# A two-layer graph network: second layer's edge weights in a PSUM bank, the last two tiles' messages staged in the key and value rows

### What does this kernel compute?

```python
# layer 0 (8 heads of 32): k, q, v are typed linear maps of x; Ratt, Rmsg by edge type
a = (kw * q_e).sum(-1) * pri[etype] / sqrt(D)
attn = softmax of a over the edges of one dst
h = typed_linear(segment_sum(mv * attn[..., None], dst), Wa, ntype, 3)
x = layernorm(x + h * alpha + x * (1.0 - alpha))
# layer 1 (16 relations)
all_msg = jnp.einsum('nf,rfo->rno', h, weight)
msg = all_msg[rel_type, src] * norm
all_gate = jnp.einsum('nf,rf->rn', h, gate_weight[..., 0])
gate = jax.nn.sigmoid(all_gate[rel_type, src])[:, None]
msg = msg * gate
agg = jax.ops.segment_sum(msg, dst, num_segments=n_nodes)
x = layernorm(x + relu(agg))
```

### What does the change do?

- **Edge weights.** Before the second layer VectorE copies all `norms` (128 x 416 floats) into bank 3 as `b_norms`, behind the copy of the node numbers, and `weigh_rows` reads the weights from there. Its instruction now has one input in SBUF and one in PSUM, and writes PSUM as before.
- **The last two tiles' messages.** `end_stage` is a view of `kv[:, 0]`, the key and value rows of the even tiles. It has room for all 16 relations of two tiles. `keep_end_message` writes there in place of `mstage`, without waits for `m_stored`; one wait for tile 24's aggregation stands before the first chunk. `store_end` stores in parts of 3, 2, 2 and 1 chunks instead of four parts of 2.

```diff
+        end_stage = kv[:NODES, 0, :, :].rearrange("p u c -> p (u c)")[:, 0:2 * RT * C].rearrange(
+            "p (k r c) -> p k r c", k=2, r=RT)
+        END_PARTS = ((0, 3), (3, 5), (5, 7), (7, 8))
...
+        b_norms = bank[3][:, 0:ROUNDS * U].rearrange("p (j u) -> p j u", j=ROUNDS)
...
-            store_messages(Round(sp, LAST, 0))
+            def store_end(f):
+                for b, (lo, hi) in enumerate(END_PARTS):
+                    sp.wait_ge(m_evac[(hi - 1) % 2], f.nth(MB, (hi - 1) // 2 + 1 + MB))
+                    sp.dma_start(mtab_n[bass.ds(f.tile * NODES, NODES), 2 * lo * C:2 * hi * C],
+                                 end_stage[:, f.par, 2 * lo:2 * hi, :].rearrange("p r c -> p (r c)")).then_inc(m_stored[b], 16)
+            store_end(Round(sp, LAST, 0))
             store_x1(Round(sp, LAST, 1))
-            store_messages(Round(sp, LAST, 1))
+            store_end(Round(sp, LAST, 1))
...
+            def keep_end_message(f, c):
+                if c == 0:
+                    act.wait_ge(gate_ready, f.done)
+                act.wait_ge(m_filled[c % 2], f.nth(MB, c // 2 + 1))
+                for k in range(2):
+                    q = 2 * c + k
+                    last = a(end_stage[:, f.par, q, :], b_m[c % 2][:NODES, k * C:(k + 1) * C],
+                             ACT.Copy, scale=gate[:NODES, f.par, q:q + 1])
+                last.then_inc(m_evac[c % 2], 1)
...
-            keep_message(o, 0)
+            act.wait_ge(agg_done, (ROUNDS - 1) * G)
+            keep_end_message(o, 0)
             keep_hT(f, 0)
-            keep_message(o, 1)
+            keep_end_message(o, 1)
...
             for c in range(CHUNKS):
-                keep_message(f, c)
+                keep_end_message(f, c)
...
-                w = norms[:, bass.ds(r.number, 1), u].rearrange("p j u -> p (j u)").unsqueeze(2).broadcast_to([P, GU, C])
+                w = b_norms[:, bass.ds(r.number, 1), u].rearrange("p j u -> p (j u)").unsqueeze(2).broadcast_to([P, GU, C])
...
             v.tensor_copy(b_iota, iota_n[:, :]).then_inc(const_ready, 1)
-            dve.wait_ge(const_ready, 2)
+            v.tensor_copy(b_norms, norms[:, :, :]).then_inc(const_ready, 1)
+            dve.wait_ge(const_ready, 3)
```

More of the change, by code:

```diff
@@ L1186, in _ @@
             o, f = Round(act, LAST, 0), Round(act, LAST, 1)
-            keep_message(o, 0)
+            act.wait_ge(agg_done, (ROUNDS - 1) * G)
+            keep_end_message(o, 0)
             keep_hT(f, 0)
-            keep_message(o, 1)
+            keep_end_message(o, 1)
             keep_hT(f, 1)
             residual(f)
-            keep_message(o, 2)
-            keep_message(o, 3)
+            keep_end_message(o, 2)
+            keep_end_message(o, 3)
             deviation(f)
-            keep_message(o, 4)
-            keep_message(o, 5)
+            keep_end_message(o, 4)
+            keep_end_message(o, 5)
             keep_x1T(f)
-            keep_message(o, 6)
-            keep_message(o, 7)
+            keep_end_message(o, 6)
+            keep_end_message(o, 7)
             gate_exps(f)
             for c in range(CHUNKS):
-                keep_message(f, c)
+                keep_end_message(f, c)
             def out_deviation(f):
```

### What does the profiler show before the change?

One profiled execution on the slowest core, in us unless ns is written; L12 is line 12 of the kernel. 1 busy time (PEld: TensorE's weight loads), 2 busy tenths in 40 slices (PEclk: granted clock), 3 DMA queues, 4 the chain that ended last, 5 costly groups with the idle time before them and its releaser, 6 DMA issues.

```text
span 1765.1 us, 20638 instructions
## 1 busy us (share of the span) xinstructions
PE 1235.6 (70%) x6342; PEld 1023.8 (58%) x6342; DVE 1126.1 (64%) x1759; ACT 607.8 (34%) x1199; POOL 941.0 (53%) x905
## 2 busy tenths in 40 slices
PE   5799999558999999999999999943333333333333
PEld 4688888547878787878787888732222222222221
DVE  4733446378777777777777778426666666666663
ACT  3222222314454545454545454522222121222221
POOL 1042000277565655555555564037777777777773
PEclk9899999869999999999999999975555555556555
DMA  6354446567676767777777776343333333333332
GB/s 145 121 145 135 132 133 226 179 181 216 209 233 214 235 213 227 221 229 219 224 228 221 233 211 220 85 122 105 107 105 105 107 106 107 106 108 105 106 109 58
DMA packets 103849, 286.53 MB, mean 162 GB/s; under 512 B 20805, under 2 KB 40409, under 8 KB 100661
## 3 DMA queue, kind: packets, MB, share of 16 engines
q0 software_dynamic: 56032, 169.34, 32.1%
q1 hardware_dynamic: 47774, 116.71, 21.8%
HBM read 189.33 MB, written 96.65 MB: 162 GB/s over the span
## 4 chain that ended last, share of the span: by engine, by line
PE 49%; POOL 26%; issue 12%; DMA 5%; DVE 5%; ACT 1%; SPq 1%; DVEq 0%; ACTq 0%; POOLq 0%
POOL kv L680 25%; PE banks L866 12%; PE banks L894 11%; PE banks L824 5%; PE banks L758 5%; PE banks L842 4%; DMA kv_table<-tstage 3%; PE banks L812 3%; PE banks L780 2%; PE banks L766 2%; PE banks L786 1%; POOL kv L666 1%; PE banks L834 1%; PE banks L858 1%; DMA x_all<-in_x 1%
## 5 line engine op out<-in xcount | busy, mean ns | idle before, releaser
L666 POOL DMA_INDIRECT kv<-kv_table,rows x416 | 457.9, 1101 | 295.9 <-PE banks L894 126.2
L680 POOL DMA_INDIRECT kv<-message_table,rows x416 | 445.8, 1072 | 202.2 <-issue 126.4
L983 PE MATMUL banks<-wr_r,onehot_r 128*121 128x512 f32 x416 | 193.3, 641 | 395.6 <-DVE wr_r L1585 395.6
L983 PEld LDWEIGHTS banks<-wr_r,onehot_r 128*121 128x121 f32 x416 | 125.0, 316 | 463.6 <-DVE wr_r L1585 313.0
L866 PE MATMUL banks<-wr_r,x1T_r 128*121 128x512 f32 x1248 | 323.2, 402 | 2.2 <-ACT mstage L1128 2.2
L1219 ACT ACTIVATE wr_r<-banks 128x1024 fp32r<-128x1024 f32 x104 | 106.4, 1023 | 416.6 <-DVE banks L1593 416.6
L866 PEld LDWEIGHTS banks<-wr_r,x1T_r 128*121 128x121 f32 x1248 | 216.7, 183 | 51.4 <-ACT mstage L1128 3.3
L1128 ACT ACTIVATE mstage<-banks,gate 121x256 f32<-121x256 f32 x416 | 171.1, 471 | 152.2 <-PE banks L866 134.5
L894 PE MATMUL banks<-kv,onehot_r 128*121 128x264 f32 x832 | 202.9, 393 | 0.0
L1593 DVE TENSOR_TENSOR banks<-kv,norms 128x1024 f32<-128x1024 f32 x104 | 128.0, 1230 | 91.4 <-DMA kv<-message_table,rows 91.4
L1585 DVE TENSOR_TENSOR wr_r<-banks,wr_r 128x1024 fp32r<-128x1024 f32 x104 | 127.2, 1223 | 86.1 <-ACT wr_r L1219 86.1
(11 more groups left out here) (141 smaller groups left out, 1490.5 us busy)
## 6 DMA issues: line engine op xcount, KB each, us to landing
message_table<-mstage SPq DMA_DIRECT2D x104, 484.0 KB
kv_table<-tstage SPq DMA_DIRECT2D x26, 1210.0 KB
kv<-kv_table,rows POOLq DMA_INDIRECT x416, 5.4
kv<-message_table,rows POOLq DMA_INDIRECT x416, 2.8
query_table<-qstage_r SPq DMA_DIRECT2D x26, 242.0 KB
qb_r<-query_table SPq DMA_DIRECT2D x26, 242.0 KB
kv<-in_Wr POOLq DMA_DIRECT2D x2, 2048.0 KB, 14.3
xb<-in_x SPq DMA_DIRECT2D x26, 121.0 KB
```

The source lines that it names most:

```text
L666: pool.indirect_dma_start(kv[:, n % 2, u, 0:2 * C], None, ktab, bass.IndirectOffsetOnAxis(ap=rows[:, 0, n, u:u + 1], axis=0)).then_inc(kv_ ...
L680: pool.indirect_dma_start(mrows[:, r.q, u, :], None, mtab, bass.IndirectOffsetOnAxis(ap=rows[:, 1, r.number, u:u + 1], axis=0)).then_inc(l ...
L983: last = mm(b_l[r.q][:NODES, 0:2 * C], onehot_r[:, r.par, u, :], rows_r[:, r.par, u, :, :].rearrange("p k c -> p (k c)"), start=(u == 0), ...
```

### What were the times without the change?

| | us |
|---|---|
| median of 3 runs | 1767.35 (1766.09 to 1767.82) |
| the profiled execution | 1766.86 |
| its span, from first to last instruction | 1765.1 |
| first gather of the second layer | 1169.9 |
| VectorE's last low part (line 1585) | 1746.30 |

### Faster or slower?

The edit saved 2.5% of the run time.

The changed kernel takes 1724.83 us (median of 4 runs, 1719.63 to 1726.1) against 1767.59 of before (4 runs, 1766.09 to 1771.12): ratio 0.975, 95% interval 0.9724 to 0.9775. The forecast was 1731 with a range of 1718 to 1743. A gather that takes longer than the usual 0.95 us is called held, and the time above 0.946 its hold. Lines of after are 11 higher than before on POOL and TensorE and 22 higher on VectorE and ScalarE's second layer.

The account below looks back on a forecast made before the run. The prediction took POOL's gathers in the second layer as the bound, passing to the VectorE-ScalarE-TensorE loop after the edit. From 1766.86 us it took 34.6 for the edge weights and 1.2 for the staging: 1731, range 1718 to 1743.

Parts of the forecast that it names:

- The bound and its cause: Second layer: POOL's gathers bound, and L1593's two SBUF inputs lengthen 98 of 416 gathers, 52.4 us in all.
- POOL's 20.0 us a tile: Second layer: with the lengthening gone, 16 gathers of 0.946 plus 0.304 us take 20.0 us a tile instead of 22.0.
- The bound passes to the loop and cashes only a part: Second layer: the VectorE-ScalarE-TensorE loop bounds after the edit, so the gain is 34.6 us of the 52.4.
- The loop's 20.8 us: Second layer: one tile without waits for rows takes 20.8 us through VectorE, ScalarE and TensorE, within 20.6 to 21.1.
- tiles closer together than 20.5: Second layer: a sign that the prediction is wrong, if tiles follow each other in less than 20.5 us.
- the 3.50 of the earlier trace rows: Second-layer loop: the step from one group's product to the next, taken as 3.50 us for third and fourth groups.
- nothing in the edit makes it busier: Second-layer loop: TensorE stays near half clock, so a group of eight matmuls keeps taking 3.77 us.
- The surcharge for PSUM read and written at once: L1593 reading and writing PSUM in one instruction: extra time taken as 0, bounded above by 1.07 us.
- The rival that ended slower: Each L1593 takes 2.3 us instead of 1.23 from reading and writing PSUM at once: 1812 us, chance 4%.
- TensorE's clock as a rival: Second layer: clock rises to 2.4 GHz, loop falls to 18.9 us, POOL's 20.0 bounds: 1713 us, chance 5%.
- The hidden copy: Before the second layer: copying the weights into the bank takes 0.6 us, hidden in VectorE's wait for rows, cost 0.
- Part 2's 1.2 us: End of the first layer: staging the last two tiles' messages without store waits gains 1.2 us, between 0.3 and 3.

Follow-up runs that it names:

- p1_weights: Kernel before with only the edge weights copied to PSUM bank 3 and read there, last two tiles' messages staged as before: 1723.76 us, ratio 0.9737 to 0.9769.
- onehot_sbuf: Changed kernel with the second layer's one-hot reading the node numbers from SBUF instead of PSUM: 1753.64 us, ratio to before 0.9908 to 0.9941.
- ahead: Changed kernel with each second-layer product issued on VectorE before the low part of the group before it: 1713.84 us, ratio to before 0.9680 to 0.9712.
- warm2: Changed kernel with 12 idle matmuls between each second-layer tile's first and second eight matmuls: 1713.79 us, ratio to before 0.9674 to 0.9707.
- p2_staging: Kernel before with only the last two tiles' messages staged in kv, edge weights left in SBUF: 1766.63 us, ratio 0.9983 to 1.0002.
- ahead_before: Kernel before with only VectorE's second-layer order changed, each product ahead of the previous group's low part: 1744.30 us, ratio 0.9845 to 0.9886.
- l0_onehot_psum: Changed kernel with the first layer's one-hot also reading the node numbers from PSUM bank 3: 1723.88 us, ratio to before 0.9725 to 0.9768.

### Why was the prediction right, and what it mis-sized?

- **The bound and its cause** (gathers held by L1593's second SBUF input, to the earlier trace rows): right, shown by p1_weights and, with the sign reversed, by onehot_sbuf. 52.4 us of lengthening were to go; 51.7 went. Gathers were forecast at 0.95 without exception; the five that the two short instructions of `finish` hold cost 0.7 us in all.
- **POOL's 20.0 us a tile**: right. 415 gathers took 519.6 us from 1169.14 to 1688.71, 1.252 each.
- **The bound passes to the loop and cashes only a part**: right. The loop was the wait that ended last, and ahead and warm2 each got back what it had kept, some 10 us. POOL's last gather came 12.0 us before VectorE's last product (1688.71 and 1700.68), not some 20, since POOL gained less on a shorter loop.
- **The loop's 20.8 us**: the term that was mis-sized. It was 20.48 on average, and over 24 tiles 0.32 makes 7.7 us, against 7.4 that the profiled execution stands below the forecast. That is outside the term's own bounds of 20.6 to 21.1, and one of the prediction's signs of being wrong (tiles closer together than 20.5) came true by a hair; what held is the total, at the edge of the 1724 to 1741 that its terms gave. The miss has two pieces. The steps between products are 3.45. The trace of before had 20 steps of 3.45 or 3.46 among the 24 without a wait; the 3.50 of the earlier trace rows stands behind a product of 1.27 us that began together with a gather, and it was taken twice. And the eight matmuls in the loop were taken at 3.77 throughout, "nothing in the edit makes it busier". The median after is 3.6, with 0.65 to 0.67 of the clock granted against 0.56 to 0.58. In p1_weights, which has the same loop (0.53 to 0.54 granted), the median is 3.77 and every fourth or fifth tile has a group of 2.9 to 3.1, which gives 20.48 as well. Which of the two an execution shows differed from run to run: the clock over the whole span is 0.863 to 0.865 in three of the changed kernel's four runs, 0.824 in one and 0.826 in all four of p1_weights. What decides it stays open.
- **The surcharge for PSUM read and written at once**: taken as 0, measured as 1219 against 1230 ns. The rival that ended slower falls.
- **TensorE's clock as a rival**: its arithmetic (loop 18.9, POOL bounds, 1713) is what warm2 reached with idle matmuls; by itself the clock went only a little of that way.
- **The hidden copy**: 0.58 us for the 0.6 forecast, fully under VectorE's wait. The "1.06 ns an element that L1593 shows" is not what its row shows, which is 1230 ns for 1024 elements, 1.20 each; the copy is too short for the difference to matter.
- **Part 2's 1.2 us**: the first gather came 0.76 earlier, out of a first layer that ran 0.9 late in this execution; counted from the start of the final messages it is 1.7, on average of the runs 1.5. No time of a kernel shows it: p2_staging is within its noise of before, and p1_weights without part 2 is as fast as the whole change.
- **What the prediction did not see**: that the holds were costly by their phase. It took them as a fixed price that only the edit could take away. The same omission made the expectation of ahead_before, 1762 to 1770, wrong by some 18 us.

### What carries over to other kernels?

When POOL's descriptor writing bounds, look at the spread of one gather against its median, and name the VectorE instruction under which the long ones start; moving one of its two SBUF inputs to PSUM freed POOL here at no cost to VectorE (1219 ns against 1230), and even another order of VectorE's instructions took 24 us off the kernel before. Then work out the next bound as a time for one tile before counting the gain, and expect the chain rather than the busy shares to show that it has passed. The same edit in a stage with another bound was worth nothing (l0_onehot_psum).

### What did the runs show of the hardware?

- A gather of 128 rows that starts under one of these VectorE instructions with two SBUF inputs ends about 0.8 us behind it: 0.79 to 0.82 behind the product of before (1.23 us, writes PSUM), 0.80 to 0.82 behind the one-hot of onehot_sbuf (2.17 us, writes SBUF). One that is already under way is not held: in the kernel before, gathers that began 0.01 to 0.26 us ahead of an L1593 took 0.95, and the earliest held one began 0.03 behind its start.
- Two tiles as inputs are not the only case. L1592 reads one tile and two numbers for each partition, all in SBUF, and the gather of 1283.04, 0.20 behind its start, ends 0.82 behind its end. Over all traces of this case those that began 0.15 or less behind the start of this instruction took 0.95. Why is open.
- The granted clock follows TensorE's work late. In the changed kernel, around the eight matmuls of 1399.38:

```profile
1399.00:1401.00 2.00, 1.62 (x4) 1.31 (x5) 1.46 (x2) 0.51 (x1) 1.39 (x3) 0.55 0.32 98
1401.00:1403.00 2.00, 1.96 (x6) 1.10 (x4) 0.00 (x0) 0.51 (x1) 1.70 (x2) 0.60 0.45 129
1403.00:1405.00 2.00, 0.00 (x0) 0.00 (x0) 1.28 (x3) 0.38 (x1) 1.39 (x3) 1.00 0.29 78
```

  The matmuls run at the lower level (0.50 from 1399.5 to 1402.5), and the full one is granted when they are nearly over (0.89 from 1402.5 to 1403, 1.00 from 1403 to 1405). A mean clock of a stretch says little of the clock that its matmuls had.
